# The order of words in a tile of 17 x 125 products, between ScalarE and VectorE

**Profiler page.** The page is one execution under the profiler, slowest core; times in us unless marked ns, Lnnn a source line. Parts: engine busy times, 40 slices in busy tenths (PEclk is TensorE's granted clock), DMA queues, the critical chain, the costliest instruction groups (busy, mean ns, idle before and its releaser), DMA issues. The chain is left out here.

```text
span 1577.2 us, 27604 instructions
## 1 busy us (share of the span) xinstructions
PE 1355.3 (86%) x8271; PEld 1041.2 (66%) x8271; DVE 1263.0 (80%) x4005; ACT 730.0 (46%) x2065; POOL 1017.9 (65%) x1137
## 2 busy tenths in 40 slices
PE   5699999946888888889888888888888889888998
PEld 4488888833666666666666666666666667665687
DVE  7899989934888888888888887888788877886344
ACT  6555555503555555544555554555455544552100
POOL 3167777767777777777777777777777777720000
PEclk9699999965999899999999999999899888999799
DMA  9111222143444444444444444444444444410762
GB/s 217 69 52 55 57 70 57 55 100 109 125 125 124 117 125 125 125 124 124 126 122 123 120 126 126 125 125 125 121 125 125 120 125 113 121 52 20 206 216 76
DMA packets 112762, 177.22 MB, mean 112 GB/s; under 512 B 36107, under 2 KB 84678, under 8 KB 112614
## 3 DMA queue, kind: packets, MB, share of 16 engines
q0 software_dynamic: 43184, 109.96, 26.6%
q1 hardware_dynamic: 52963, 44.64, 10.4%
q10 hardware_dynamic: 16466, 20.88, 3.9%
HBM read 139.74 MB, written 35.65 MB: 111 GB/s over the span
## 5 line engine op out<-in xcount | busy, mean ns | idle before, releaser
L1218 POOL DMA_INDIRECT big<-node_table,rest x825 | 795.6, 964 | 238.7 <-issue 224.9
L1304 PE MATMUL psum<-big 128*125 128x257 f32 x1700 | 428.4, 409 | 71.7 <-DVE big L1841 71.7
L1304 PEld LDWEIGHTS psum<-big 128*125 128x125 f32 x1700 | 336.8, 203 | 134.9 <-DVE big L1841 78.6
L1454 ACT ACTIVATE rest<-big,rest 128x125 f32<-128x125 bf16 x850 | 268.3, 490 | 135.9 <-DVE rest L1789 135.9
L1841 DVE TENSOR_SCALAR big<-big,rest 128x125 f32<-128x125 bf16 x850 | 170.8, 295 | 0.0
L376 POOL DMA_INDIRECT edge_groups<-rest x112 | 139.7, 1247 | 27.6 <-issue 26.8
L1796 DVE TENSOR_REDUCE rest<-rest 128x125 f32<-128x2125 f32 x50 | 118.3, 2367 | 34.4 <-ACT rest L1454 34.4
L1445 ACT COPY big<-psum 125x1024 bf16<-125x1024 bf16 x150 | 103.8, 763 | 9.4 <-PE psum L1280 9.4
L1325 PE MATMUL psum<-rest,big 128*125 128x512 f32 x208 | 99.7, 601 | 0.0
L1339 PE MATMUL psum<-big 125*128 125x512 f32 x208 | 97.9, 593 | 0.0
L1357 PEld LDWEIGHTS psum<-rest 128*125 128x125 f32 x200 | 26.0, 190 | 101.8 <-DVE rest L1667 101.7
(11 more groups left out here) (439 smaller groups left out, 2624.7 us busy)
## 6 DMA issues: line engine op xcount, KB each, us to landing
big<-node_table,rest POOLq DMA_INDIRECT x825, 2.8
slice_weights<-rest ACTq DMA_DIRECT2D x51, 252.0 KB
big<-slice_weights SPq DMA_DIRECT2D x50, 252.0 KB, 3.4
node_table<-big SPq DMA_DIRECT2D x50, 126.0 KB
normalised_turned<-big SPq DMA_DIRECT2D x50, 125.0 KB, 2.2
rest<-normalised_turned SPq DMA_DIRECT2D x50, 125.0 KB, 2.4
out_dram<-rest ACTq DMA_DIRECT2D x50, 125.0 KB
X<-in_x_dram SPq DMA_DIRECT2D x5, 1120.0 KB
```

The source lines that it names most:

```text
L1218: pool.indirect_dma_start(Gt[:, u, q * TW:(q + 1) * TW], None, table, bass.IndirectOffsetOnAxis(ap=item[:, u, 2 * q:2 * q + 1], axis=0)).t ...
L1304: mm = pe.matmul(bank[bAgg][0:R, 0:D + 1], P[:, u, q, :], Gt[:, at, q * TW:q * TW + D + 1], start=q == 0, stop=q == Q - 1)
L1454: act.activation(V[:, :, q], O[:, u, q, 0:R], ACT.Copy, scale=score[:, u, q:q + 1]).then_inc(s_v, 1)
```

**Old kernel.**

- median of 3 runs: 1573.12 us (1570.05 to 1575.45)
- profiled execution: its time, its span: 1578.96 us, 1577.2 us
- mean granted TensorE clock: 0.935 of full speed
- TensorE matmul busy: 1355.3 us (86%)
- VectorE busy: 1263.0 us (80%)
- GpSimd busy: 1017.9 us (65%)
- ScalarE busy: 730.0 us (46%)
- one item, in the middle of the loop: 20.3 to 23.1 us

**Computes.**

```python
v = jax.nn.leaky_relu(a1[row] + a2[col], negative_slope=LEAKY_SLOPE)
m = jax.ops.segment_max(v, row, num_segments=n)
ev = jnp.exp(v - m[row])
s = jax.ops.segment_sum(ev, row, num_segments=n)
att = ev / s[row]
out = jax.ops.segment_sum(att[:, None] * h[col], row, num_segments=n)
```

**Patch.** The tile `V` is laid out chunk by row in place of row by chunk. ScalarE's 125 results of a chunk, which lay 17 words apart, lie next to each other. VectorE's maximum still goes over the 17 chunks of each row, whose words lay next to each other and now lie 125 words apart. Size of the tile, instructions, their order and their waits are the same.

```diff
-            V = a.take(128, R, Q)
+            V = a.take(128, Q, R)
...
                         for q in PARTS[part]:
-                            act.activation(V[:, :, q], O[:, u, q, 0:R], ACT.Copy, scale=score[:, u, q:q + 1]).then_inc(s_v, 1)
+                            act.activation(V[:, q, :], O[:, u, q, 0:R], ACT.Copy, scale=score[:, u, q:q + 1]).then_inc(s_v, 1)
...
                         dve.wait_ge(s_v, Q * i + Q)
                         dve.wait_ge(s_mostT, i)
-                        dve.tensor_reduce(most, V, AX, ALU.max).then_inc(s_most, 1)
+                        dve.tensor_reduce(most, V.rearrange("p q r -> p r q"), AX, ALU.max).then_inc(s_most, 1)
```

**Predicted.** The prediction took TensorE and VectorE taking turns to set the loop's period, with ScalarE busy under half of the time. It summed 1573 us less 1 to 3 us saved to 1571 us, range 1564 to 1612 us.

**After the run.** Run time went up by 2.3%.

The changed kernel takes 1609.62 us (median of 10 runs, 1600.37 to 1618.14) against 1574.29 us before (10 runs, 1569.64 to 1577.16): a ratio of 1.023, 95% interval 1.0201 to 1.0258. It is slower by 2.3%, about 35 us. The instructions are the same on every engine, in the same order. One of the ten executions of the kernel with contiguous writes and contiguous reads, told further down, was a slow one (1615.16 us at a granted clock of 0.910) and is left out of its ratio.

A forecast was written before the change was run, and what follows sets the result against it.

The forecast's parts named there:

- the step likelier than not leaves the maximum at 2367 ns: VectorE's maximum of 2125 words: reading 125 words apart was held likelier than not to keep 1.1 ns a word.
- the likeliest case: Whole kernel: 1573 us less 1 to 3 us saved, so 1571 us; chance of within 0.3% 0.47, faster 0.15.
- contiguous writes shorten the product: ScalarE's 17 products of an item: contiguous writes might shorten each from 490 ns, even by 40 ns.
- nine products, each shorter by 40 ns: ScalarE's last nine products before the maximum: savings of 40 ns each would cover VectorE's 0.36 us late start.
- this wait is hardly on the path: VectorE's 0.36 us wait before the maximum: starting earlier mostly lengthens its later waits, 0.30 us at L1673 and 0.46 at L1681.
- 1 to 3 us are to be had: Loop over 50 items: saving from the earlier maximum, chiefly in items without a later long wait and in the first.
- the other side: VectorE's stepped maximum at twice the time a word: 2.2 us more, 1.1 hidden, some 40 us over 36 items; slower 0.38.

**Why the prediction was wrong.**

The main cause of the measured outcome: VectorE's maximum over 17 chunks takes 4175 ns in place of 2367 once its 2125 words are read 125 words apart. With the stepped read alone put into the kernel before, the maximum took 4177 ns and the kernel 1616.32 us (ratio 1.0271); with the contiguous writes kept and the read made contiguous, 2367 ns and 1568.36 us (ratio 0.9966). And with no step at all, but a maximum made as long by more words (4190 ns), the kernel took 1617.67 us. It is the length that costs, and the step makes the length. Of the 1.81 us that a maximum takes longer, an item at the full granted clock keeps 0.79 us; most of the rest falls into waits that VectorE had before.

- The prediction said that the step likelier than not leaves the maximum at 2367 ns, 1.1 ns a word, and gave no measured row for it. **This is the step that failed.** The stepped read takes 1.96 ns a word (4175 / 2125), and so the likeliest case, 1571 us, did not come; the kernel took 1609.62 us against 1574.29. With steps from 1 to 125 words in the same place, 1 and 2 words cost 2367 ns, 3 words 3090 ns, and all from 4 words on 3775 to 4174 ns. The Trainium skill, SBUF — State Buffer, Specifications (TRN2), speaks of 16-byte lines that want at least two hits each for full bandwidth. By that rule a step of 2 words of 4 bytes is free, one of 4 words never hits a line twice, and one of 3 words does so in part; the durations agree as to where the price begins. Why the steps from 4 to 125 words differ among each other is open.
- It had a hint at hand that it used for one engine only: before the change, ScalarE wrote with a step of 17 words, and a product of 125 words took 490 ns, while its activation of 256 contiguous words (L701) took 385 ns:

```profile
L701 ACT ACTIVATE rest<-psum 125x256 f32<-125x256 f32 x50 | 19.2, 385 | 100.1 <-PE psum L540 100.1
```

  It allowed that contiguous writes shorten the product, and they do, to 386 ns, 0.83 ns a word less; it didn't ask the same of VectorE's read. The row is another instruction on another engine, so a hint and no more.
- It said that nine products, each shorter by 40 ns, cover VectorE's wait of 0.36 us ahead of the maximum. This term was mis-sized too. (Of the 34.4 us of idle time that it gave for that wait, 16.8 are the first maximum's.) Each product is 104 ns shorter, but they overlap and start 291 ns apart, 293 ns before, so only the last one's end moved: the wait fell to 0.25 us. The Trainium skill, ScalarE: Activation LUTs, What ACT_TABLE_LOAD costs, gives for an activation with one pointer operand 186 + 93 ns and 0.833 ns an element, and an overlap of 93 ns with the next. An estimate from these figures for 125 elements is 383 ns and a spacing of 290 ns, which the contiguous products agree with, while the stepped ones (490 ns, 293 ns apart) overlapped by nearly 200 ns.
- It said that this wait is hardly on the path, and that 1 to 3 us are to be had. With contiguous writes and reads the ratio was 0.9966 (0.9933 to 0.9999), which holds that and up to 0.7%; the items at the full granted clock took 20.45 us in the mean, as before.
- It priced the other side as: maximum 2.2 us longer, 1.1 us of it hidden (0.36 us by its earlier start, 0.30 and 0.46 us in two waits for TensorE), 1.1 us exposed in 36 items, 1612 us. The mechanism held, and that the total came so near is in part luck, as its terms were others. The maximum is 1.81 us longer. An item at the full clock takes 0.79 us more, so about 1.0 us is hidden, 0.11 of it by the earlier start and most of the rest in VectorE's waits. Only 25 items are of that kind (20 us). Six more than before have a lower granted clock (12 us), which the prediction had not counted. Items at the lower clock, where TensorE is late, absorbed nearly all of the longer maximum: 22.42 us in the mean against 22.41, and 0.1 us more at the same grant. The count of items with a lowered grant follows the maximum's length, by one profiled execution each: 18 of 49 before, 14 with contiguous writes and reads, 24 in the changed kernel, 29 with the stepped read alone, 27 with the maximum made longer by words. Why, no run shows.

So it named the waits that hide part of a longer maximum, and put the maximum's added length at nothing. What the rest of the loss passes through is open: with TensorE's turn of the maximum moved behind the tokens, TensorE's new wait for the maximum was gone, but the kernel took 1678.37 us, as VectorE then waited 1.0 us an item for the turned maximum, at a mean granted clock of 0.877 against 0.929.

**What to carry to other kernels.**

When a layout makes one engine contiguous and another stepped, price both sides from their own instructions: here 850 products became 104 ns shorter, which gave nothing but the last one's end, and 50 maxima 1.81 us longer. In the reduction measured here, of f32 words in SBUF on VectorE, a step of two words is free, and from four words on it takes 1.6 to 1.8 times as long. An engine whose instructions overlap is judged by their spacing, not by the length of one.

**What the runs showed of the hardware.**

- VectorE's reduction of 2125 f32 words: 2367 ns at steps of 1 and 2 words, 3090 ns at 3, 3954 to 4002 ns at 4 to 8, 3775 to 3791 ns at 16, 32 and 64, and 4174 ns at 125. Why 125 words cost 0.4 us more than 64 no run shows.
- ScalarE's write with a step of 17 words makes an instruction of 125 words 104 ns longer, but leaves the spacing of instructions behind each other as it was (293 and 291 ns).
- The granted TensorE clock moves with small changes of the kernel, and with it the time. In the runs of the kernel before the mean grant went from 0.947 (1562.82 us) to 0.933 (1581.38 us). Over all runs it was 0.940 before, 0.929 in the changed kernel, and 0.877 with TensorE's turn of the maximum moved behind the tokens, which took 1678.37 us. In the changed kernel's profile 24 of 49 items have a lowered grant, before 18. A maximum made longer by words alone gives 27. Why, no run here isolates.
